# Weight sums one problem sooner, five s buffers, paced Wd parts and later token sums in a fused attention and feed-forward kernel

### Which function is being tuned?

```python
xn = layernorm(x)                           # per core [2048, 2048]
# attention-like part
Xn2 = layernorm(xn) * gamma + beta
Q, K, V = split(Xn2 @ W_in + b_in)
K, V = rotary(K), rotary(V)
A = 0.5 * sum_over_tokens(K/|K| * V/|V|) + 0.5
s = (A * Q) @ W_out + b_out + xn
# feed-forward part, integer weights minus 128, HID = 5632
gate = silu((xn @ (Wg - 128).T) * s_gate)
up   = (xn @ (Wu - 128).T) * s_up
f    = ((gate * up) @ (Wd - 128).T) * s_down
out = x + s * silu(f)
```

### What was edited?

Four things. The weight sums of tile m+1 (subtract 128 from both weights, five sums) are done after the h products of problem (m, 0), no longer in the middle of (m, 1); those of the last tile stay where they are. There are five xs buffers, no longer three. The four parts of the second Wd chunk are each loaded after one more tile of the down product has ended. The token sums follow Q blocks 5 to 12, not 3 to 10.

```diff
-    RA, RB = at(155, 9), at(196, 9.5)
+    RA, RB = at(151, 13), at(196, 9.5)
...
-    xs2 = RA.al("xs2", [128, 512], F32)
-    xs = [RA.al(f"xs{i}", [128, 512], F32) for i in range(2)] + [xs2]
+    late = [RA.al(f"xs{i}", [128, 512], F32) for i in range(2, 5)]
+    xs = [RA.al(f"xs{i}", [128, 512], F32) for i in range(2)] + late
...
-            e.dma_start(s_scr[t // 16, t % 16], xs[t % 3]).then_inc(d_ss[t % 3], 16)
+            e.dma_start(s_scr[t // 16, t % 16], xs[t % 5]).then_inc(d_ss[t % 5], 16)
...
-            if t >= 3:
-                e.wait_ge(d_ss[t % 3], 16 * (t // 3))
+            if t >= 5:
+                e.wait_ge(d_ss[t % 5], 16 * (t // 5))
...
             for s in range(4):
+                if n == 1:
+                    e.wait_ge(t_d, s + 1)
                 load_wd(n, s)
...
             e.tensor_tensor(m145, m45, bank(i, 4), ALU.add).then_inc(v_m145, 1)
-            if p == 1 and m < NHT - 2:
-                weights(m + 1)
             if (m, p) == (NHT - 2, 0):
                 weights(NHT - 1)
...
                 e.scalar_tensor_tensor(hst[c % 4], (c21, c22)[half], suP[:, m:m + 1], (c11, sig2)[half],
                                        ALU.mult, ALU.mult).then_inc(v_h, 1)
+            if p == 0 and m < NHT - 2:
+                weights(m + 1)
...
-            if 3 <= m < 11:
-                token_sum(2 * (m - 3))
-                token_sum(2 * (m - 3) + 1)
+            if 5 <= m < 13:
+                token_sum(2 * (m - 5))
+                token_sum(2 * (m - 5) + 1)
```

More of the change, by code:

```diff
@@ L202, in build_program @@
     d_xy = [sem(f"d_xy{i}") for i in range(3)]
-    d_ss = [sem(f"d_ss{i}") for i in range(3)]
+    d_ss = [sem(f"d_ss{i}") for i in range(5)]
     d_wf = [sem("d_wf0"), sem("d_wf1")]
@@ L360, in prog_sync @@
         e.wait_ge(t_m, 7 * NPR)
-        for i in range(3):
-            e.wait_ge(d_ss[i], 16 * (22 if i == 0 else 21))
+        for i in range(5):
+            e.wait_ge(d_ss[i], 16 * (13 if i < 4 else 12))
         for b in range(4):
@@ L463, in prog_gpsimd @@
             e.wait_ge(d_xy[t % 3], 16 * (t // 3 + 1))
-            if t >= 3:
-                e.wait_ge(d_ss[t % 3], 16 * (t // 3))
-            e.tensor_scalar(xs[t % 3], x_y[t % 3], nmA[:, il:il + 1], rstdA[:, il:il + 1],
+            if t >= 5:
+                e.wait_ge(d_ss[t % 5], 16 * (t // 5))
+            e.tensor_scalar(xs[t % 5], x_y[t % 3], nmA[:, il:il + 1], rstdA[:, il:il + 1],
                             ALU.add, ALU.mult).then_inc(g_xs, 1)
@@ L662, in prog_vector @@
                     e.wait_ge(d_bo[j % 2], 16 * (j // 2 + 1))
-                own(e.tensor_tensor(xs[t % 3], xs[t % 3], boB[j % 2], ALU.add))
+                own(e.tensor_tensor(xs[t % 5], xs[t % 5], boB[j % 2], ALU.add))
                 e.wait_ge(t_y, t + 1)
-                e.tensor_tensor(xs[t % 3], xs[t % 3], ps[t % 4], ALU.add).then_inc(v_s, 1)
+                e.tensor_tensor(xs[t % 5], xs[t % 5], ps[t % 4], ALU.add).then_inc(v_s, 1)
                 if il >= 8 and j < 3:
@@ L824, in prog_scalar @@
                 e.wait_ge(t_xt, t - 1)
-            e.activation(xnb[t % 2], xs[t % 3], AF.Copy).then_inc(a_xb, 1)
+            e.activation(xnb[t % 2], xs[t % 5], AF.Copy).then_inc(a_xb, 1)
         for i, (m, p) in enumerate(PROBLEMS):
```

### Where does the old version spend its time?

One profiled execution on the slowest core, in us unless ns is written; L12 is line 12 of the kernel. 1 busy time (PEld: TensorE's weight loads), 2 busy tenths in 40 slices (PEclk: granted clock), 3 DMA queues, 4 the chain that ended last, 5 costly groups with the idle time before them and its releaser, 6 DMA issues.

```text
span 2874.2 us, 36357 instructions; the slowest of 8 cores (2854.3 to 2874.2 us)
## 1 busy us (share of the span) xinstructions
PE 2668.0 (93%) x12184; PEld 1205.9 (42%) x12432; DVE 1255.4 (44%) x1981; ACT 527.3 (18%) x1028; POOL 540.0 (19%) x517
## 2 busy tenths in 40 slices
PE   5999899989988989999999999999998899999999
PEld 2544344434444434434444444344343344444444
DVE  4832566101144485555555554555556123322322
ACT  3622232211211111211121111112111000000000
POOL 2410000000111223333333333333333100000000
PEclk9999999999999999999999999999999999999999
DMA  7841622444255432323323323324533977674762
GB/s 188 202 85 32 137 68 66 93 119 107 71 145 151 139 80 50 66 53 59 63 49 65 63 48 66 57 54 73 104 61 60 215 203 163 187 219 103 162 156 66
DMA packets 191082, 298.21 MB, mean 104 GB/s; under 512 B 105777, under 2 KB 118193, under 8 KB 182705
## 3 DMA queue, kind: packets, MB, share of 16 engines
q0 software_dynamic: 22032, 114.34, 23.4%
q1 hardware_dynamic: 168866, 181.53, 21.4%
HBM read 343.03 MB, written 67.12 MB: 143 GB/s over the span
## 4 chain that ended last, share of the span: by engine, by line
PE 81%; DVE 7%; DMA 7%; issue 3%; SPq 0%; POOL 0%; ACT 0%; DVEq 0%; ACTq 0%; POOLq 0%
PE ps L956 33%; PE ps L1003 19%; PE ps L919 7%; PE ps L887 7%; PE ps L877 7%; PE ps L948 6%; DVE wsB L645 4%; DMA hT<-h_scr 2%; DMA wvB<-wv 1%; DMA s_scr<-xs 1%; DVE wgB L638 1%; DMA rop<-rope 1%; DVE wuB L638 1%; DMA p_t<-p_scr 1%; PE ps L901 1%
## 5 line engine op out<-in xcount | busy, mean ns | idle before, releaser
L1003 PE MATMUL ps<-wdB,hT 128*128 128x512 bf16 x2759 | 608.7, 380 | 18.4 <-DMA hT<-h_scr 15.4
L956 PE MATMUL ps<-sumB,wsB 128*128 128x512 bf16 x2071 | 467.6, 379 | 2.2
L1003 PEld LDWEIGHTS ps<-wdB,hT 128*128 128x128 bf16 x2816 | 276.2, 98 | 350.7 <-issue 20.9
L956 PE MATMUL ps<-xnT,wsB 128*128 128x512 bf16 x1379 | 326.6, 388 | 1.7 <-issue 0.2
L956 PEld LDWEIGHTS ps<-sumB,wsB 128*128 128x128 bf16 x2112 | 206.7, 98 | 249.1
L956 PE MATMUL ps<-xnT,wuB 128*128 128x512 bf16 x691 | 198.6, 436 | 96.8 <-DVE wsB L645 91.1
L877 PE MATMUL ps<-wkB,xn2T 128*128 128x512 bf16 x1003 | 235.8, 385 | 21.8 <-DMA wkB<-wk 10.2
L887 PE MATMUL ps<-wvB,xn2T 128*128 128x512 bf16 x1000 | 233.2, 382 | 8.9 <-DMA wvB<-wv 7.5
L948 PE MATMUL ps<-woB,qT 128*128 128x512 bf16 x998 | 235.7, 388 | 4.0 <-DVE xnT L656 1.6
L919 PE MATMUL ps<-xn2T,wqB 128*128 128x512 bf16 x1002 | 222.4, 380 | 1.3 <-issue 0.2
L956 PEld LDWEIGHTS ps<-xnT,wsB 128*128 128x128 bf16 x1408 | 142.4, 101 | 181.5 <-issue 27.4
(11 more groups left out here) (91 smaller groups left out, 2192.3 us busy)
## 6 DMA issues: line engine op xcount, KB each, us to landing
wdB<-wd POOLq DMA_DIRECT2D x24, 1408.0 KB, 24.6
wgB<-wg POOLq DMA_DIRECT2D x44, 512.0 KB, 6.0
wuB<-wu POOLq DMA_DIRECT2D x44, 512.0 KB, 8.8
h_scr<-hst SPq DMA_DIRECT2D x176, 128.0 KB, 7.2
hT<-h_scr SPq DMA_DIRECT2D x16, 1408.0 KB, 9.1
x_t<-x SPq DMA_DIRECT2D x16, 1024.0 KB, 8.1
x_y<-x SPq DMA_DIRECT2D x64, 256.0 KB, 3.7
s_scr<-xs SPq DMA_DIRECT2D x64, 256.0 KB, 2.2
```

Source lines behind the costliest of these rows:

```text
L956: ins = e.matmul(bank(i, j), a[:, k, :], b[:, k, :], start=(k == 0), stop=(k == 7))
L1003: ins = e.matmul(ps[t % 8], hT[il][:, k, :], wdB[SLOT_OF[n]][:, k, :], start=(k == order[0] * SEG), stop=(k == order[3] * SEG + SEG - 1))
```

### How long did it take before?

| | us |
|---|---|
| median of 3 runs | 2874.4 (2872.18 to 2876.76) |
| profiled execution | 2875.79 |
| its span, slowest core | 2874.2 |
| cores, least to most | 2854.3 to 2874.2 |
| PE busy | 2668.0 (93%) |
| DVE busy | 1255.4 (44%) |
| POOL busy | 540.0 (19%) |
| ACT busy | 527.3 (18%) |

### What happened to the run time?

New time over old: 0.9569, so faster.

The changed kernel takes 2751.2 us (2749.79 to 2752.93), against 2875.58 us for the kernel before in the same comparison: ratio 0.9569, 95% interval 0.9552 to 0.9586, 124 us faster. The prediction was 2712 us with a range to 2750: the gain is large, but 39 us of what was forecast are missing and the time lies 1.2 us above the range. Ratios leave out executions in which the cores of one die or of both show a lower clock and take longer, and of the kernel with the pacing alone, whose profiled execution is such a one, only cores 4 to 7 are read.

A forecast was written before the change was run, and what follows sets the result against it. The prediction took TensorE to bound the kernel and its pauses to be what the change acts on; savings of 88 + 43 + 9 + 11 + 12 = 163 us gave 2712 us, range 2695 to 2750.

The forecast's parts named there:

- moving the sums of the next hidden tile to the end of the first problem: Gate and up stage: TensorE's waits for the next tile's weight sums, 91.1 us at 43 tiles, shrink by about 88 us.
- One size was read too high: Gate and up stage: a pair of subtractions and five sums takes about 4.9 us on DVE.
- The last tile's: Gate and up stage: the pause of the last tile, 3.3 us, keeps its place.
- Clock: Gate and up stage: pauses also lower the granted clock; 43 of some 47 us lost this way come back.
- the paced Wd loads: Down stage: waits for hT, 15.4 us, shrink when the Wd parts stop competing; 12 us saved with clock.
- The s stage: Waits for xnb, 20.0 us behind s stores: five buffers save 9 us, since x loads meet the same traffic.
- The token sums: Q stage: the 9.7 us waits for p_t go, since two blocks later the traffic is past; 11 us with clock.
- The slow outcome that was named: Moved sums wait for DMA and hold DVE in every tile, 3 us more over 42 tiles: 3000 us; slower 0.02.
- Its other half: Down stage, within the named slow outcome of 3000 us: the paced Wd parts come late for the second block.

### Why was the prediction right about the gain and wrong about its size?

**The cause of the gain: the weight sums no longer stop TensorE.** The prediction said that moving the sums of the next hidden tile to the end of the first problem gives back some 88 us of waits and 43 us of clock. The gate and up stage fell from 1204.7 to 1078.0 us, by 126.7. TensorE's waits for the sums fell from 91.1 us over 43 pauses to 7.9 us over two, which is 83.2 of them. With this move alone in the kernel before, the whole kernel took 2748.8 us, ratio 0.9546, as much as the full change with 0.9569. With the sums left where they were but four of the five left out from the third hidden tile on, so that DVE ended about 2.4 us sooner, the kernel took 2743.2 us: the pauses of 2.0 us were the cost, and what followed them. That late additions on DVE are not the cost by themselves shows in the changed kernel, where the first addition behind the sums comes 3.4 us late (3.3 in the kernel before) and TensorE does not stop. One size was read too high on the way: the two subtractions and five sums take 4.5 us from the first start to the last end (1525.45 to 1529.94), not 4.9.

Two pauses remain. The second tile's shrank from 4.9 to 2.3 us only, since DVE was still busy with sums of the activations. The last tile's did not stay at 3.3 us as the prediction had it; it grew to 5.6 us: its loads still leave just after the start of the problem ahead of it and land some 9 us later, and TensorE now runs that problem in 12.3 us where it took 13.9 with the low clock behind a pause.

**Clock.** The prediction read from one pause with a granted clock of 0.57 behind it, and from a stretch of the last stage without pauses at 1.00, that pauses of 2 us cost clock too. This held. In the kernel before, the granted clock of the 4 us after a pause was 0.57 to 0.62 for 25 of the 43 pauses and 1.00 for the other 18; such a stretch loses 1.5 to 1.7 us (4 times 0.38 to 0.43), and the 25 together 42 us. Over the whole stage the mean granted clock, to a third digit, was 0.963 before and 0.993 after, which is 44 and 8 us lost; on the eight cores it was 43 to 46 us before and 4 to 8 after. So the clock gave back 36 of the 43.5 us that the waits leave, not all of them, as the prediction's subtraction took it. The other 7 are, by an estimate, the pauses' own: a wait is counted from the modelled end of the last matmul, 0.379 us after its start, while matmuls otherwise start 0.216 us apart, so a pause is 0.16 us longer than its row says, 6.7 us over the 41 that are gone. So the forecast of 43 us was right as a sum, and five sixths of it were clock.

The two levels of the granted clock behind these means are the half and the full clock, 1.2 and 2.4 GHz. The Trainium skill, "TensorE: Matmul & The Clock Gate", section "A second HAM failure mode: psum-queue depth-cycling", describes a kernel whose short idle spells between groups of matmuls made the clock swing between half and full while the median matmul stayed at 379 ns. This trace agrees: the median matmul of the stage is 379 ns before and after, and the longest 634 ns.

**The step that failed: the paced Wd loads.** The prediction said that the waits for hT shrink when the four parts of the second Wd chunk are loaded one tile apart, worth 12 us. The down stage grew by 21.3 us instead, from 633.1 to 654.4. With the pacing taken out of the changed kernel the stage took 629.4 to 636.0 us and the kernel 2738.3; with the pacing alone put into the kernel before, that kernel was 0.66% slower (ratio 1.0066, 1.0038 to 1.0094). Two things were wrong in the step.

First, on the slowest core the pacing thinned the traffic little. The first two tiles of the down product end together, so two of the four parts left at 2114.34 and 2117.18 us, within 3 us, right beside the hT loads. The hT loads landed 48.6 us after their issue (median), 49.5 before, and that core still waited 14.2 us for hT, 15.4 before. Over the eight cores the waits for hT went from 10.3 to 16.1 us to between nothing and 14.6.

Second, the start of the third chunk's loads hangs on TensorE's eighth tile, and nothing ties it to DVE. DVE finishes the tiles behind TensorE, held by the x and s loads, and subtracts 128 from the second chunk in between. In the kernel before, its last subtraction began just as the third chunk's loads left (2336.53 and 2336.91 us on the slowest core, within 2.4 us on all eight). With the pacing the four loads left ahead of it on every core: by 5 us on the core with 0.5 us of wait, and by 27 us on the slowest, where an x load then took 22.16 us, DVE stood, and TensorE waited 21.15 us for wdB. Three cores (0, 3 and 5) had no wait for hT at all, as forecast, reached the end of the eighth tile 77 us into the stage where the slowest core needed 92, and paid 33 us of waits for wdB. Holding the third chunk's loads until DVE has finished the second, with the pacing kept, brought the longest wait for wdB on any core to 3.9 us and the stage to 626.5 to 632.8 us. That settles the mechanism: an order of transfers, not late parts; on no core of the changed kernel did a subtraction wait for its own part. It also shows what the pacing can give here when it harms nothing: the median of the cores is 631.1 us with it and 632.7 without, so 12 us was too much in any case.

The Trainium skill, "DMA: Bandwidth & Descriptors", section "Issuing engines are not separate DMA queues", says that transfers started by different engines end up on the same 16 DMA engines and interleave there. The run agrees: the x load that SyncE issued took 22.16 us beside the four loads that GpSimd had issued 4.3 us ahead of it, against a median of 7.2 us for the x loads between 2096 and 2220 us.

**The s stage.** The prediction gave five s buffers 9 us of the 20.0 us of waits for xnb, since the x loads meet the same Wo traffic. Saved were 6.1 us, and 14.6 us of waits stay. What GpSimd waited for in this stage changed its name, from the s stores before to the x loads after (waits of GpSimd, before and then after):

```profile
POOL xs L466 <- DMA s_scr<-xs: 197.5, 57, 15.0
```

```profile
POOL xs L466 <- DMA x_y<-x: 173.6, 53, 16.2
```

The reason was right, its size 3 us too high. x_y still has three buffers, and its longest wait of 16.2 us is as long as that for the stores, 15.0. How much five buffers give varies by core: the waits for xnb were 16.5 to 20.0 us before (median 18.5), 8.8 to 18.3 after (median 13.1), and 11.0 to 21.0 (median 16.3) in the changed kernel without the pacing, which does nothing in this stage.

**The token sums.** Two Q blocks later, they were to give 11 us with their clock. The row behind that, from the kernel before:

```profile
PE ps L901 <- DMA p_t<-p_scr: 9.7, 2, 5.4
```

The Q stage fell by 13.0 us on the slowest core and by 10.1 in the median of the cores, to 241.0 us, and no wait for p_t is left. This step was right.

**The sum.** 126.7 + 13.0 + 6.1 - 21.3 and 1.7 us of scatter in the K and V stage make the 122.8 us between the two spans. Of the 39 us missing against the forecast, 33 are the down stage: 12 that did not come and 21 that it lost. Without the pacing the kernel took 2738.3 us, still 26 us above the 2712 forecast. The slow outcome that was named, DVE held in every tile by the loads of the gate weights, did not happen: over the whole gate and up stage DVE waited for them once, 3.5 us at the last tile. Its other half, trouble with the second block of Wd, did, though not by the parts coming late.

### What carries over to other kernels?

Work of a second engine that prepares the next tile belongs where a whole step of TensorE still lies ahead; each pause that this takes away is worth its own length and, here, nearly half as much again in clock. Before a load is moved or spaced out, list what is released when TensorE gets ahead: a load tied only to TensorE's progress can overtake the small loads of an engine that lags behind, so tie it to the lagging engine as well. More buffers on one side of a chain can move most of the wait to the next ring with few buffers.

### What was not expected of the hardware?

Pauses of 2.0 us were enough to cost clock, though not each one was followed by a lower clock: 25 of the 43 were, and 18 were not (granted 1.00 in the 4 us after the pause that ended at 1503.86 us, 0.61 after the one that ended at 1530.19; the clock is the third figure from the end):

```profile
1503.86:1507.86 4.00, 4.00 (x19) 1.86 (x20) 3.46 (x4) 1.55 (x3) 2.31 (x3) 1.00 0.00 0
1530.19:1534.19 4.00, 4.00 (x12) 1.54 (x13) 3.46 (x4) 1.32 (x2) 2.31 (x3) 0.61 0.00 0
```

And in the new place the sums meet a GpSimd operation: the first sum took 1.56 us in place of 0.69 while GpSimd's m45 (m<-m4s,m5s) ran, and that one took 1.50 us in place of 1.26. This is the rule and not one tile: the first sum took over 1.4 us in 39 of 44 tiles, in none before, and m45 in 40 of 88, in 2 before. In the kernel with only the sums moved the counts are the same, so it comes with their new place. GpSimd's busy time in the gate and up stage rose from 400.0 to 424.6 us, and the fills of xs, a part of the five buffers and not of this, took another 16 us more. No wait of TensorE is put down to either.
